# Three stages of a graph kernel: two engine orders with fewer lags, and weights brought one stage ahead

## The chip, the cores and the metric

The kernel runs on one core of a Trainium2 chip. The metric is the device time of one execution in microseconds (us), taken as the median of several executions. Engines are named as in the profile: PE is TensorE (PEld its weight loads), DVE is VectorE, ACT is ScalarE, POOL is GpSimd, SP is SyncE, which here only issues transfers.

## The reference

The reference is four graph layers on 50,000 nodes of 128 values and 25,000 edges that are sorted by their target `dst`. Each layer reads `h = relu(layernorm(x))` and adds its result to `x`. Two of them matter here, the second and the fourth:

```python
# layer 1
m = relu(concat(h[src], h[dst]) @ W_edge + b_edge)
neigh = segment_sum(m, dst)
x = x + relu(((1 + eps) * h + neigh) @ W1 + b1) @ W2 + b2
# layer 3
W = (ssp(edge_attr @ mlp_w1 + mlp_b1) @ mlp_w2 + mlp_b2) * 0.5 * (cos(edge_weight * pi / 6) + 1)
agg = segment_sum((h @ lin1_w)[src] * W, dst)
x = x + ssp(agg @ lin2_w + lin2_b) @ lin_w + lin_b        # ssp(v) = softplus(v) - log 2
```

## The kernel before, in words

The program is a row of stages. Each stage is a `Block` in which every engine has its own instruction stream, and all engines meet at the end of a stage. Edges are worked on in chunks of 512 (four tiles of 128 by 128); there are 49 such chunks, `n = s.echunks`. Three stages are touched.

- **`edge_update`** (L1831, tiles named `update_`): the second layer for the nodes that have edges. SP brings the node rows `xh`; DVE adds the edge sums to them (`sums`, `rest`); PE turns the result (`turn`), multiplies by `w1` (`up`), ACT takes it (`take`, `relu`), PE multiplies by `w2` (`down`), DVE adds the stream and takes the moments for the next norm (`finish`, `coefs`), ACT applies the norm (`root`, `apply`), and POOL scatters the 4 tiles of the chunk to HBM (`scatter_rows`, L1440).
- **`filter_messages`** (L2586, tiles named `edge_`): the messages of the last layer. POOL gathers the source rows (`gather_rows`, L1433), SP brings the edge attributes. Two branches meet: attributes (PE `turn_attr`, ACT `take_attr`, PE `project_attr`, ACT `magnitude`, `decay`, `logarithm`, DVE `soften`, PE `filt`) and rows (DVE `move`, `measure`, `moments`, ACT `spread_log`, `spread`, DVE `cut`, `cut_shift`, ACT `apply`, PE `turn_h`, ACT `take_h`, PE `project_h`, ACT `take_rows`). DVE multiplies the two (`product`), PE turns the product back (`back`), and DVE adds it to the running sum (`add`: 4 instructions, each waiting for the one before).
- **`last_update`** (L2833, tiles again named `update_`): the last layer's update for these nodes, built like `edge_update`: DVE `sums`, PE `turn`, ACT `take`, PE `up`, DVE `take`, ACT `soft` (three functions), DVE `result`, PE `down`, DVE `finish`, POOL scatters 4 tiles.

`each_phases(engine, n, phases, ring)` writes the order on each engine: in step c the engine runs its phases in the order of the list, and a phase with lag i works on chunk c - i. So the list is at once the order within a step and the number of steps by which a phase comes late. The first steps (a multiple of the ring of 4, as many as the largest lag needs) are written out, then a loop runs 4 steps per turn, then the last steps are written out. After the last chunk the largest lag is the number of steps that still have to be run. Waits are on counters: every phase waits for its inputs and for its output buffer (rings of 2 or 4).

A chunk is the same amount of work at any lag. `sent(...)` in `finish` and `apply` waits until the scatter of the chunk 4 earlier has landed.

Before their first chunk, the two update stages bring their weights (SP: 4 transfers in `edge_update` at L1853 to L1857, 6 in `last_update` at L2855 to L2860), and `last_update` then makes a split bias on DVE (L2883 to L2890).

## Time and profile before

| | us |
|---|---|
| median of 3 runs (5415.86 to 5418.18) | 5417.05 |
| the profiled execution | 5408.91 |
| its span, first to last instruction | 5407.1 |
| `edge_update`, first transfer to last scatter | 3564.12 to 3852.32 |
| `filter_messages`, first gather to last sum | 4802.61 to 5112.0 |
| `last_update`, first instruction to last scatter | 5114.41 to 5396.36 |

Busy over the whole span: DVE 71%, PE 66%, ACT 55%, POOL 53%. Those are means over some twenty stages with different bounds, so for this change only the three stretches above are read. Times of instructions in the profile count from the start of the span; "idle before <-X" is what ended the engine's idle time in front of an instruction.

### The profile page before, as it was taken

To read this page: it belongs to the slowest core of one execution; us is meant where nothing else is said; L and a number is where in the kernel's file an instruction comes from. 1 tells how busy PE (TensorE), PEld (TensorE's weight loads), DVE (VectorE), ACT (ScalarE), POOL (GpSimd) and SP (SyncE) were. 2 spreads that over 40 slices of the span, in tenths; PEclk is the share of its full clock that TensorE was granted. 3 is DMA by queue.
4 is the path that set the end of the run, shared out by engine and by line. 5 is a ranking of instruction groups with operands and counts; after the bars stand their busy time and mean duration, and the time that the engine had idled before them with its cause. 6 is when DMAs were issued, how large, how long until landed. Compare 5 with 4: busy or idle time off the path is not lost. (4 is left out here: it accounts for less than half of the span.)

```text
span 5407.1 us, 93488 instructions
## 1 busy us (share of the span) xinstructions
PE 3586.8 (66%) x18936; PEld 2415.0 (45%) x18936; DVE 3824.1 (71%) x15144; ACT 2993.3 (55%) x8824; POOL 2890.1 (53%) x2795
## 2 busy tenths in 40 slices
PE   6688533999998988999977677756100024447764
PEld 5546411899997763444445455533100001124442
DVE  7788655999997982222268688788488877748763
ACT  8816300555554664554579566655366655559752
POOL 0027676566665663222200677747777745477377
PEclk9999755999999999999999899988555556669986
DMA  8802211111112873333389899965222224332122
GB/s 281 292 22 53 40 50 42 30 31 31 31 31 82 222 194 84 93 91 90 92 319 399 272 315 314 305 196 185 87 76 75 76 87 125 108 99 68 41 88 66
DMA packets 511248, 700.29 MB, mean 130 GB/s; under 512 B 127092, under 2 KB 286324, under 8 KB 511064
## 3 DMA queue, kind: packets, MB, share of 16 engines
q1 hardware_dynamic: 420120, 552.71, 32.2%
q0 software_dynamic: 90944, 145.77, 9.6%
q14 instruction: 147, 1.20, 0.1%
q8 instruction: 37, 0.61, 0.0%
HBM read 385.67 MB, written 326.86 MB: 132 GB/s over the span
## 5 line engine op out<-in xcount | busy, mean ns | idle before, releaser
L1402 ACT ACTIVATE mlp_g<-mlp_psG,mlp_b 128x512 f32<-128x512 f32 x392 | 269.3, 687 | 333.1 <-PE mlp_psG L1378 332.7
L1417 DVE SCALAR_TENSOR_TENSOR mlp_u<-mlp_psU,mlp_b,mlp_t 128x512 f32<-128x512 f32 x98 | 73.6, 751 | 532.3 <-PE mlp_psU L1384 532.3
L1433 POOL DMA_INDIRECT mlp_attr_rows<-in_edge_attr,dst_edge x196 | 195.2, 996 | 458.8 <-DMA attr_sorted<-mlp_attr_rows 419.8
L1433 POOL DMA_INDIRECT edge_from_rows<-normed_stream,edge_twice x196 | 211.3, 1078 | 366.7 <-DVE edge_twice L1714 307.2
L1049 POOL DMA_INDIRECT attend_hs<-normed,attend_gidx x196 | 275.7, 1407 | 220.2 <-ACT attend_gidx L1131 188.3
L1197 PE MATMUL attend_psM<-ident,attend_prod 128*128 128x128 f32 x3136 | 382.3, 275 | 0.8 <-DVE attend_prod L1119 0.8
L2538 PE MATMUL fold_psF<-dst_through,ones 128*128 128x1 f32 x2 | 0.6, 347 | 573.8 <-PEq L142 573.8
L1197 PEld LDWEIGHTS attend_psM<-ident,attend_prod 128*128 128x128 f32 x3136 | 375.2, 192 | 3.6 <-DVE attend_prod L1119 1.4
L1378 PE MATMUL mlp_psG<-mlp_t,mlp_w 128*128 128x512 f32 x784 | 355.3, 596 | 12.8 <-ACT mlp_t L1396 12.8
L1384 PE MATMUL mlp_psU<-mlp_g,mlp_w 128*128 128x512 f32 x784 | 352.3, 592 | 0.0
L1440 POOL DMA_INDIRECT out<-fold_y,dst_last x196 | 194.2, 991 | 221.3 <-ACT fold_y L2506 171.0
L1440 POOL DMA_INDIRECT normed<-update_h,dst_last x196 | 204.5, 1043 | 114.9 <-ACT update_h L722 60.4
L2538 PEld LDWEIGHTS fold_psF<-dst_through,ones 128*128 128x128 f32 x2 | 0.5, 310 | 574.0 <-issue 574.0
L1057 POOL DMA_INDIRECT attended<-attend_y,attend_sidx x196 | 213.9, 1091 | 76.0 <-issue 57.0
L1440 POOL DMA_INDIRECT rec_dst<-dst_sort_recs,moments_place x196 | 191.4, 977 | 108.4 <-issue 74.6
L1076 DVE TENSOR_TENSOR attend_prod<-attend_qvk 128x1024 f32<-128x1024 f32 x196 | 238.0, 1214 | 10.7 <-ACT attend_qvk L1146 10.6
L1440 POOL DMA_INDIRECT out<-update_y,dst_last x196 | 198.5, 1013 | 83.8 <-issue 58.8
L1119 DVE TENSOR_TENSOR attend_prod<-attend_prob,attend_qvk 128x1024 f32<-128x1024 f32 x196 | 238.6, 1218 | 2.4 <-PE attend_psM L1197 2.2
L1378 PEld LDWEIGHTS mlp_psG<-mlp_t,mlp_w 128*128 128x128 f32 x784 | 149.9, 191 | 201.9 <-issue 199.6
L1433 POOL DMA_INDIRECT edge_rows<-normed_stream,dst_key x196 | 205.0, 1046 | 59.7 <-issue 59.7
L1433 POOL DMA_INDIRECT edge_rows<-out,dst_other x196 | 203.9, 1041 | 59.6 <-issue 57.1
L1081 DVE TENSOR_REDUCE attend_score<-attend_prod 128x64 f32<-128x1024 f32 x196 | 234.7, 1197 | 0.1
(590 smaller groups left out, 12864.7 us busy)
## 6 DMA issues: line engine op xcount, KB each, us to landing
normed_stream<-norm_xh SPq DMA_DIRECT2D x98, 512.0 KB, 4.6
edge_xh<-normed_stream SPq DMA_DIRECT2D x196, 256.0 KB, 5.8
norm_xin<-in_x SPq DMA_DIRECT2D x194, 256.0 KB
normed<-norm_h SPq DMA_DIRECT2D x98, 256.0 KB, 3.2
attended<-norm_y SPq DMA_DIRECT2D x98, 256.0 KB, 3.4
moments_y<-attended SPq DMA_DIRECT2D x98, 256.0 KB
mlp_out<-moments_turned SPq DMA_DIRECT2D x98, 256.0 KB
mlp_y<-mlp_out SPq DMA_DIRECT2D x98, 256.0 KB
```

Of the source, the lines that this page charges most:

```text
L1049: pool.indirect_dma_start(out=hs[:, u, :], out_offset=None, in_=H, in_offset=bass.IndirectOffsetOnAxis(ap=gidx[:, u:u + 1], axis=0), bound ...
L1057: pool.indirect_dma_start(out=Y, out_offset=bass.IndirectOffsetOnAxis(ap=sidx[:, u:u + 1], axis=0), in_=y[:, u, :], in_offset=None, bounds ...
L1076: nc.vector.tensor_tensor(prod[:, u % 2].rearrange("p (h g d) -> p h g d", h=HEADS, g=HEADS), q4, k4, ALU.mult).then_inc(prod_done, 1)
L1081: nc.vector.tensor_reduce(score[:, u % (2 * G), :], prod[:, u % 2].rearrange("p (a d) -> p a d", d=DH), AX.X, ALU.add).then_inc(score_done, 1)
L1119: nc.vector.tensor_tensor(prod2[:, u % 2].rearrange("p g (h d) -> p g h d", h=HEADS), p4, v4, ALU.mult).then_inc(mix_done, 1)
L1197: last = nc.tensor.matmul(psM[v][:], prod2[:, v, g, :], k.ident[:], start=g == 0, stop=g == HEADS - 1)
L1378: nc.tensor.matmul(psG[m][:], w1[:, m * P:(m + 1) * P], t[:, u, :], start=True, stop=True).then_inc(G_ps, 1)
L1384: last = nc.tensor.matmul(psU[u % 2][:], w2[:, m, :], g[:, u % 2, m, :], start=m == 0, stop=m == M - 1)
L1402: nc.scalar.activation(g[:, u % 2, m, :], psG[m][:], ACT.Gelu, bias=b1[:, m:m + 1]).then_inc(G_sb, 1)
L1417: nc.vector.scalar_tensor_tensor(u_sb[:, u, :], psU[u % 2][:], b2[:], t[:, u, :], ALU.add, ALU.add).then_inc(U_sb, 1)
L1433: pool.indirect_dma_start(out=dst, out_offset=None, in_=table, in_offset=bass.IndirectOffsetOnAxis(ap=idx, axis=0), bounds_check=bound, oo ...
L1440: pool.indirect_dma_start(out=table, out_offset=bass.IndirectOffsetOnAxis(ap=idx, axis=0), in_=src, in_offset=None, bounds_check=bound, oo ...
```

## The change

It does four things.

1. In `edge_update` and `last_update` the weights are no longer brought. `edge_messages`, the stage ahead of the first, keeps what it had brought already (`layer`), and `filter_messages`, ahead of the second, brings `last_update`'s weights and makes its split bias (`ends`).
2. ACT in `edge_update` runs `apply` right behind `root`, ahead of `take` and `relu`.
3. In `filter_messages` the lags of PE, ACT and DVE are cut, the largest from 10 to 7, and the order within a step is another.
4. In `last_update` the largest lag is cut from 8 to 6.

```diff
+class LayerWeights:
+        self.w1, self.w2, self.b1, self.eps1 = sb("w1", [P, D]), sb("w2", [P, D]), sb("b1", [P, 1]), sb("eps1", [P, 1])
 def edge_messages(...)
+        w1, plain_w1, w2, b1, eps1 = st.sb("w1", [P, D]), layer.w1, layer.w2, layer.b1, layer.eps1
-                nc.vector.tensor_scalar(w1[:], w1[:], eps1[:], None, ALU.mult).then_inc(eps_done, 1)
+                nc.vector.tensor_scalar(w1[:], plain_w1[:], eps1[:], None, ALU.mult).then_inc(eps_done, 1)
 def edge_update(...)
-                sp.dma_start(w1[:], L1["W1"][:, :]).then_inc(weights, 16)
-                sp.dma_start(w2[:], L1["W2"][:, :]).then_inc(weights, 16)
-                sp.dma_start(b1[:], column(L1["b1"])).then_inc(weights, 16)
-                    sp.dma_start(eps1[:], L1["eps"].rearrange("(a b) -> a b", a=1).broadcast_to([P, 1])).then_inc(weights, 16)
-                dve.wait_ge(weights, 16 * 4)
-                nc.vector.tensor_scalar(eps1[:], eps1[:], 1.0, None, ALU.add).then_inc(eps_done, 1)
-                each_phases(act, n, [(4, root), (1, take), (2, relu), (4, apply)], R)
+                each_phases(act, n, [(4, root), (4, apply), (1, take), (2, relu)], R)
 def filter_messages(...)
+                for dst, src in ((ends.w1, L3["lin2_w"][:, :]), (ends.w2, L3["lin_w"][:, :]), (ends.b1, column(L3["lin2_b"]))):
+                    sp.dma_start(dst[:], src).then_inc(ends_got, 16)
+                sp.wait_ge(blank, 3)
+                for i in range(3):
+                    sp.dma_start(bias[32 * i:32 * i + 1, :], row(L3["lin_b"])).then_inc(biases, 16)
+                pool.memset(bias[:], 0.0).then_inc(blank, 1)
+                pool.memset(bias16[:], 0.0).then_inc(blank, 1)
+                pool.memset(ends.ones16[:], 1.0).then_inc(blank, 1)
-                each_phases(act, n, [(5, take_h), (7, take_rows), (1, take_attr), (1, spread_log), (3, magnitude), (3, decay), (1, spread),
-                                     (3, apply), (3, logarithm)], R)
+                each_phases(act, n, [(1, take_attr), (1, spread_log), (3, take_h), (3, magnitude), (3, decay), (1, spread), (4, take_rows),
+                                     (2, apply), (3, logarithm)], R)
+                dve.wait_ge(blank, 3)
+                dve.wait_ge(biases, 48)
+                for i in range(3):
+                    one = slice(32 * i, 32 * i + 1)
+                    last = nc.vector.tensor_tensor(bias[one, :], bias[one, :], still_rows[one, :], ALU.subtract)
+                last.then_inc(widened, 1)
+                dve.wait_ge(widened, 1)
+                split_bias(nc, dve, halved, bias, rest, bias16)
+                nc.vector.tensor_copy(ends.wide16[:], bias16[:, 0:1, :].broadcast_to([P, J, D])).then_inc(widened, 1)
-                each_phases(dve, n, [(10, add), (8, product), (2, cut), (0, move), (2, cut_shift), (4, soften), (0, measure),
+                each_phases(dve, n, [(7, add), (2, cut), (0, move), (2, cut_shift), (5, product), (4, soften), (0, measure),
                                      (0, moments)], R)
-                each_phases(pe, n, [(4, turn_h), (6, project_h), (7, filt), (9, back), (2, project_attr), (0, turn_attr)], R)
+                each_phases(pe, n, [(5, filt), (3, turn_h), (4, project_h), (6, back), (2, project_attr), (0, turn_attr)], R)
 def last_update(...)
...
-                dve.wait_ge(weights, 48)
-                each_phases(dve, n, [(4, take), (0, sums), (6, result), (8, finish)], R)
+                each_phases(dve, n, [(3, take), (0, sums), (4, result), (6, finish)], R)
-                each_phases(act, n, [(2, take), (5, soft)], R)
+                each_phases(act, n, [(1, take), (3, soft)], R)
-                pe.wait_ge(weights, 48)
-                pe.wait_ge(widened, 2)
-                each_phases(pe, n, [(1, turn), (3, up), (7, down)], R)
+                each_phases(pe, n, [(1, turn), (2, up), (5, down)], R)
```

In `last_update` all that stood ahead of the first phase on SP, POOL and DVE is gone: the six transfers, the three memsets and the making of the bias.

The order of the instructions shows it at three places. First ACT in `edge_update`, step 4, the first one with an `apply`. Before:

```order
L707 ACTIVATE update_ln_std<-update_ln_mv,eps_col 128x4
L1921 COPY update_rT<-update_psT 128x512
L1926 ACTIVATE update_a<-update_psA,update_b 128x512
L722 ACTIVATE update_h<-update_x,update_ln_bias,update_ln_scale 128x128 x4
L707 ACTIVATE update_ln_std<-update_ln_mv,eps_col 128x4
```

and now:

```order
L707 ACTIVATE update_ln_std<-update_ln_mv,eps_col 128x4
L722 ACTIVATE update_h<-update_x,update_ln_bias,update_ln_scale 128x128 x4
L1918 COPY update_rT<-update_psT 128x512
L1923 ACTIVATE update_a<-update_psA,layer_b 128x512
L707 ACTIVATE update_ln_std<-update_ln_mv,eps_col 128x4
```

The four `update_h` (`apply`) of a chunk moved ahead of the copy from `psT` (`take`) and of `update_a` (`relu`).

Second PE in `filter_messages`, one full step near the end of the stage. Before:

```order
L2804 MATMUL edge_psH<-ident,edge_hin 128x128 x4
L2815 MATMUL edge_psL<-edge_hT,edge_lin 128x512
L2820 MATMUL edge_psW<-edge_soft,edge_w 128x512
L67 REGISTER_ALU
L2826 MATMUL edge_psR<-ident,edge_msg 128x128 x4
L2810 MATMUL edge_psV<-edge_aT,edge_w 128x512
L67 REGISTER_ALU
L2797 MATMUL edge_psA<-ident,edge_attr 128x128 x4
```

and now:

```order
L2847 MATMUL edge_psW<-edge_soft,edge_w 128x512
L2831 MATMUL edge_psH<-ident,edge_hin 128x128 x4
L2842 MATMUL edge_psL<-edge_hT,edge_lin 128x512
L67 REGISTER_ALU
L2853 MATMUL edge_psR<-ident,edge_msg 128x128 x4
L2837 MATMUL edge_psV<-edge_aT,edge_w 128x512
L67 REGISTER_ALU
L2824 MATMUL edge_psA<-ident,edge_attr 128x128 x4
```

`psW` (`filt`) moved from the third place of the step to the first.

Third DVE at the head of `last_update`, behind the end of the stage ahead of it. Before:

```order
L2784 COPY carry<-edge_psA 128x128
L2617 UNCONDITIONAL_BRANCH
L2880 UNCONDITIONAL_BRANCH
L2886 TENSOR_TENSOR update_bias<-update_bias,still_rows 1x128 x3
...
L2890 COPY update_wide<-update_bias 128x512
L1821 SCALAR_TENSOR_TENSOR update_total<-carry,dst_first,edges 128x128 x16
L2569 TENSOR_SCALAR update_ssp_v<-update_psA,update_b 128x512
L1821 SCALAR_TENSOR_TENSOR update_total<-carry,dst_first,edges 128x128 x4
```

and now:

```order
L2810 COPY carry<-edge_psA 128x128
L2624 UNCONDITIONAL_BRANCH
L2894 UNCONDITIONAL_BRANCH
L1830 SCALAR_TENSOR_TENSOR update_total<-carry,dst_first,edges 128x128 x12
L2564 TENSOR_SCALAR update_ssp_v<-update_psA,last_b 128x512
L1830 SCALAR_TENSOR_TENSOR update_total<-carry,dst_first,edges 128x128 x4
L2564 TENSOR_SCALAR update_ssp_v<-update_psA,last_b 128x512
L1830 SCALAR_TENSOR_TENSOR update_total<-carry,dst_first,edges 128x128 x4
```

The making of the bias is gone from here, and three chunks of sums instead of four stand ahead of the first `update_ssp_v` (`take`).

## Rows read from the trace of the kernel before

**Rows 1.** Timeline of edge_update, head and end: start, duration, engine, line, operation [idle before]
```profile
3564.12 0.38 SPq L1853 DMA_DIRECT2D update_w<-in_L_gnn_W  x1
3565.96 14.81 SPq L1861 DMA_DIRECT2D update_xh<-own_rows  x5
3570.70 0.75 DVE L1896 SCALAR_TENSOR_TENSOR update_rst<-update_xh,update_eps,update_total 128x512 f32<-128x512 f32 x1 [0.49 <-DMA update_xh<-own_rows]
3583.71 0.16 DVE L716 SCALAR_TENSOR_TENSOR update_ln_bias<-update_ln_mv,update_ln_scale 128x4 f32<-128x4 f32 x1
3585.83 0.58 ACT L1921 COPY update_rT<-update_psT 128x512 f32<-128x512 f32 x1 [2.36 <-PE update_psT L1941]
3586.89 1.64 ACT L722 ACTIVATE update_h<-update_x,update_ln_bias,update_ln_scale 128x128 f32<-128x128 f32 x4
3589.40 1.14 POOL L1440 DMA_INDIRECT normed<-update_h,dst_last  x1 [55.49 <-ACT update_h L722]
3852.32 0.97 POOL L1440 DMA_INDIRECT normed<-update_h,dst_last  x1 [0.30 <-issue]
```
**Rows 2.** Groups by line, POOL in edge_update: busy us, mean ns | idle before
```profile
L1440 POOL DMA_INDIRECT normed<-update_h,dst_last x196 | 204.5, 1043 | 114.9 <-ACT update_h L722 60.4 <-issue 53.9 <-DMA normed<-update_h,dst_last 0.6
```
**Rows 3.** Timeline, head of filter_messages
```profile
4804.69 15.53 SPq L2631 DMA_DIRECT2D edge_attr<-attr_sorted  x16
4809.22 0.69 DVE L2733 TENSOR_TENSOR edge_moved<-edge_rows,still_rows 128x512 f32<-128x512 f32 x1 [1.66 <-DMA edge_rows<-out,dst_other]
4814.29 0.69 DVE L2733 TENSOR_TENSOR edge_moved<-edge_rows,still_rows 128x512 f32<-128x512 f32 x1 [2.94 <-DMA edge_rows<-out,dst_other]
```
**Rows 4.** Busy time of each engine in the middle of filter_messages
```profile
core 0: us, PE busy (x) PEld busy (x) DVE busy (x) ACT busy (x) POOL busy (x), PEclk, DMA share, GB/s
4830.00:5060.00 230.00, 170.62 (x710) 96.60 (x711) 182.48 (x671) 209.22 (x487) 177.91 (x172) 0.97 0.27 67
```
**Rows 5.** Timeline, middle of filter_messages
```profile
4930.58 0.69 DVE L2733 TENSOR_TENSOR edge_moved<-edge_rows,still_rows 128x512 f32<-128x512 f32 x1
4947.17 0.75 DVE L2772 SCALAR_TENSOR_TENSOR edge_msg<-edge_psW,edge_b,edge_hl 128x512 f32<-128x512 f32 x1 [0.24 <-DVE edges L2778]
4947.91 0.69 DVE L2733 TENSOR_TENSOR edge_moved<-edge_rows,still_rows 128x512 f32<-128x512 f32 x1
4953.37 0.68 DVE L2733 TENSOR_TENSOR edge_moved<-edge_rows,still_rows 128x512 f32<-128x512 f32 x1
```
**Rows 6.** Timeline, end of filter_messages: the last move, then sums
```profile
5077.64 0.68 DVE L2733 TENSOR_TENSOR edge_moved<-edge_rows,still_rows 128x512 f32<-128x512 f32 x1
5099.85 1.50 DVE L2778 SCALAR_TENSOR_TENSOR edges<-edges,dst_same,edge_psR 128x128 f32<-128x128 f32 x4
5107.65 1.50 DVE L2778 SCALAR_TENSOR_TENSOR edges<-edges,dst_same,edge_psR 128x128 f32<-128x128 f32 x4
5110.49 1.50 DVE L2778 SCALAR_TENSOR_TENSOR edges<-edges,dst_same,edge_psR 128x128 f32<-128x128 f32 x4 [1.34 <-PE edge_psR L2826]
```
**Rows 7.** Timeline, head and end of last_update
```profile
5114.42 0.20 POOL L2869 MEMSET update_bias<- 128x128 f32 x1 [48.46 <-POOLq L142]
5117.70 0.87 DVE L2886 TENSOR_TENSOR update_bias<-update_bias,still_rows 1x128 f32<-1x128 f32 x3 [4.47 <-DMA update_bias<-in_L_gnn_lin_b]
5121.07 2.18 DVE L1821 SCALAR_TENSOR_TENSOR update_total<-carry,dst_first,edges 128x128 f32<-128x128 f32 x8
5125.57 1.91 PE L2942 MATMUL update_psA<-update_sT,update_w 128*128 128x512 f32 x2
5137.88 0.68 DVE L2909 TENSOR_TENSOR update_y<-update_psB,update_xin 128x512 f32<-128x512 f32 x1
5139.43 2.35 POOL L1440 DMA_INDIRECT out<-update_y,dst_last  x1 [24.41 <-DVE update_y L2909]
5396.36 0.97 POOL L1440 DMA_INDIRECT out<-update_y,dst_last  x1 [0.30 <-issue]
```
**Rows 8.** Groups by line, POOL in last_update
```profile
L1440 POOL DMA_INDIRECT out<-update_y,dst_last x196 | 198.5, 1013 | 83.8 <-issue 58.8 <-DVE update_y L2909 24.4 <-DMA out<-update_y,dst_last 0.6
```

More of the change, by code:

```diff
@@ L1828, in tile_rows, with edge_update @@
     return table.rearrange("(p t) d -> p t d", p=P)[:, bass.ds(c * J, J), :]
-def edge_update(nc, k, s, plan, L1, H, own, kept_rows, edges, carry, still_rows):
+def edge_update(nc, k, s, plan, layer, H, own, kept_rows, edges, carry, still_rows):
     with Stage(nc, "update1") as st:
@@ L1852, in _ @@
             def _(sp):
-                sp.dma_start(w1[:], L1["W1"][:, :]).then_inc(weights, 16)
-                sp.dma_start(w2[:], L1["W2"][:, :]).then_inc(weights, 16)
-                sp.dma_start(b1[:], column(L1["b1"])).then_inc(weights, 16)
-                with nc.allow_non_contiguous_dma("one value to all partitions"):
-                    sp.dma_start(eps1[:], L1["eps"].rearrange("(a b) -> a b", a=1).broadcast_to([P, 1])).then_inc(weights, 16)
                 def load(c, u):
@@ L2614, in filter_messages @@
             st.sem(v) for v in ("chain", "zeroed", "carried", "taken", "turns", "cos_done", "sin_done", "shift_ps", "shifted", "stepped"))
+        bias, rest, bias16 = st.sb("bias", [P, D]), st.sb("rest", [P, D]), st.sb("bias16", [P, 2, D], BF16)
+        blank, biases, halved, widened, ends_got = (st.sem(v) for v in ("blank", "biases", "halved", "widened", "ends_got"))
         n = s.echunks
@@ L2827, in back, with last_update @@
                     last.then_inc(R_ps, 1)
[L2828 removed]
+                each_phases(pe, n, [(5, filt), (3, turn_h), (4, project_h), (6, back), (2, project_attr), (0, turn_attr)], R)
                 pe.wait_ge(chain, n * J)
                 nc.tensor.matmul(psA[:, 0:D], plan.carry[:], edges[:, s.T * D:], start=True, stop=True).then_inc(carried, 1)
[L2833 removed]
+def last_update(nc, k, s, plan, stream, out, edges, carry, ends):
     with Stage(nc, "update3") as st:
@@ L2854, in _ @@
             def _(sp):
-                sp.dma_start(w1[:], L3["lin2_w"][:, :]).then_inc(weights, 16)
-                sp.dma_start(w2[:], L3["lin_w"][:, :]).then_inc(weights, 16)
-                sp.dma_start(b1[:], column(L3["lin2_b"])).then_inc(weights, 16)
-                sp.wait_ge(blank, 3)
-                for i in range(3):
-                    sp.dma_start(bias[32 * i:32 * i + 1, :], row(L3["lin_b"])).then_inc(biases, 16)
                 def load(c, u):
@@ L2881, in _ @@
             def _(dve):
-                dve.wait_ge(blank, 3)
-                dve.wait_ge(biases, 48)
-                for i in range(3):
-                    one = slice(32 * i, 32 * i + 1)
-                    last = nc.vector.tensor_tensor(bias[one, :], bias[one, :], still_rows[one, :], ALU.subtract)
-                last.then_inc(widened, 1)
-                dve.wait_ge(widened, 1)
-                done = split_bias(nc, dve, halved, bias, rest, bias16)
-                nc.vector.tensor_copy(wide16[:], bias16[:, 0:1, :].broadcast_to([P, J, D])).then_inc(widened, 1)
-                dve.wait_ge(weights, 48)
                 def sums(c, u):
@@ L2985, in program @@
         second_norm(nc, k, s, a["x"], t["U"], t["XH"], shift_rows, coefs[2], coefs[3])
-        edge_messages(nc, k, s, dst_plan, L1, t["XH"], t["H"], t["out"], t["own"], edges, carry, still_rows)
-        edge_update(nc, k, s, dst_plan, L1, t["H"], t["own"], t["kept"], edges, carry, still_rows)
+        with ExitStack() as inner:
+            layer = LayerWeights(inner, nc)
+            edge_messages(nc, k, s, dst_plan, L1, t["XH"], t["H"], t["out"], t["own"], edges, carry, still_rows, layer)
+            edge_update(nc, k, s, dst_plan, layer, t["H"], t["own"], t["kept"], edges, carry, still_rows)
         with ExitStack() as inner:
@@ L2993, in program @@
             hyperbolic_results(nc, k, s, dst_plan, t["out"], t["kept"], t["stream"], edges, late, norms, lengths, t["Y"])
-        filter_messages(nc, k, s, dst_plan, L3, t["attr"], t["out"], edges, carry, still_rows)
-        last_update(nc, k, s, dst_plan, L3, t["stream"], t["out"], edges, carry, still_rows)
+        ends = LastWeights(stack, nc)
+        filter_messages(nc, k, s, dst_plan, L3, t["attr"], t["out"], edges, carry, still_rows, ends)
+        last_update(nc, k, s, dst_plan, t["stream"], t["out"], edges, carry, ends)
 def tables(nc, s):
```

42 lines of the change are left out of this document (21 added, 21 removed).

## The prediction

> **What bounds the kernel now.** I read the groups by line first, stage by stage, then the windows of each engine, and last the timeline at the heads and ends of the stages, since a lag is paid there and not in the middle.
>
> In `edge_update` the row of POOL's scatters is the one to look at [rows 2]: 196 of them, 1043 ns each, and nearly all of the idle time is "issue" (53.9 us, about 0.3 each), apart from the wait for the very first one. From the first scatter to the last, 3589.40 to 3852.32 [rows 1], POOL waits for nobody. `last_update` reads the same [rows 8]: 1013 ns each, 58.8 us of issue, one wait of 24.4 us ahead of the first, then 5139.43 to 5396.36 without a pause [rows 7]. **So in both update stages only one thing counts: when the first scatter starts.** Anything that changes later is hidden behind POOL.
>
> `filter_messages` is different. In its middle [rows 4] ACT is busy 209 of 230 us, DVE 182, POOL 178, PE 171, which by the shares points at ACT. The timeline says DVE: from one `move` to the next are 5.46 us (4947.91 to 4953.37 [rows 5]), and in that step no DVE instruction waits for another engine; the idle 21% are the gaps between dependent small instructions and the four chained adds. Over a whole turn of the loop of four steps it is 22.79 us (4930.58 to 4953.37), 0.95 over 4 x 5.46: about 0.24 twice for a product that waits for `psW` (the second row of that group, [rows 5]) and about 0.48 for the turn of the loop itself. At its head the stage hangs on the gathers instead (both moves wait for `edge_rows` [rows 3]), and at its end it is a chain over all engines: from the last `move` at 5077.64 to the last sum at 5110.49 + 1.50 are 34.35 us [rows 6].
>
> **The change part by part.** Sums are made against the profiled execution, 5408.91 us (span 5407.1); the median of the runs shown is 8.1 us above it, and I carry my difference over to the median.
>
> *edge_update, weights.* Four transfers leave the head of SP's queue. They take 3564.12 to 3565.96, 1.84 us, and the first `rest` waits for the load behind them (0.49 <-DMA at 3570.70) [rows 1]. DVE's wait for the weights and its one small add go too, ahead of that same load. Gain 1.84; the low end is 0, if the load lands no sooner, the high end is the same 1.84.
>
> *edge_update, apply ahead of take.* The first `apply` can start when its coefficients are there, 3583.71 + 0.16 = 3583.87. It started at 3586.89, since the copy at 3585.83 ahead of it waited for PE, and `relu` came behind that [rows 1]. Gain 3.0. What is late next: `take` and `relu` of each step now stand behind 1.64 us of `apply`, so the following chunks come some 0.7 later than they would. POOL needs a chunk every 5.4 us ((3852.32 - 3589.40) / 195 x 4), and chunk 1 has a margin of about 2 us, chunk 2 about 0.7. I take 2.7 of the 3.0, ends 0 and 3.0. Later `apply` waits for a landed scatter and `take`, `relu` wait behind it; POOL then has more than two chunks in front of it, so that costs nothing while it has them; if it had none, each step would cost up to those 0.7.
>
> *Stage ahead of it.* `edge_messages` writes the scaled `w1` into another tile. Same instructions: 0, behind its own transfers.
>
> *filter_messages, head.* POOL makes three memsets (the first takes 0.20 [rows 7]) ahead of the gathers: +0.6, and it is on the path, as the gathers are. SP gets six more transfers ahead of the attribute loads at 4804.69: at 0.46 each (1.84 / 4) they go to 4807.5, and the biases need about 1.1 more (in `last_update` DVE started at 5117.70 behind the last of them). DVE then makes the bias, 5117.70 to 5121.07, 3.4 us [rows 7]. The first `move` goes from 4809.22 to about 4812. The cover is the gather: the second `move` sat idle 2.94 us ahead of 4814.29 for its rows [rows 3]. So 0; without that cover +2.8. The attribute branch is put back by the same 2.8, and has idle of its own at the head.
>
> *filter_messages, middle.* `filt` is now first in PE's step, `product` later in DVE's, so the two waits of 0.24 for `psW` should go; the loop's turn stays. DVE's step stays 5.46. I put the new order on a time line of one step: PE reaches `filt` 1.0 after DVE's step begins and `product` is due at 3.1; ACT reaches `take_h` about when `turn_h` is done, and its own step is 5.2 (209.22 / 230 of 5.7). No wait closes a ring longer than 5.46. The loop covers 9 turns instead of 8. 22.3 instead of 22.79 per turn over the 34 chunks that do not hang on the gathers: -2.7 after rounding for the ends. Ends: 0, and -6 if DVE's loop turn is hidden too.
>
> *filter_messages, end.* Seven steps instead of ten follow the last chunk. The largest term, and it has three readings. A mean step of the drain is 32.85 / 10 = 3.3, so three are -9.9. But the steps at its start carry ACT's long `apply` and cannot be dropped; those at its end do little: three pitches from 5099.85 to 5107.65 are 7.80 [rows 6]. Walking the new order by the row durations, step by step from the last `move`, I come to 26.6 us in place of 34.35, -7.75, the same as dropping three short ones. The other end: if the seven left all cost what the first five do ((5099.85 - 5077.64) / 5 = 4.4), it is 31.1 + 1.5 = 32.6, -1.8.
>
> *last_update, head.* All between 5114.42 and 5121.07 in front of the first `sums` leaves: -6.65 [rows 7]. ACT's table load and the first stream load run beside the first sums. This one has hardly a lower end.
>
> *last_update, lags.* The first `finish` comes in step 6 instead of 8. Eight steps took 5121.07 to 5137.88, 2.10 each. Two dropped would be -4.2; but chunk 0 has to go through the same eleven instructions, at the low clock at first (two `psA` matmuls take 1.91 us at 5125.57), and each remaining step holds more, so the low end is 0. In my walk `psA` starts one transposition sooner (-1.1) and the steps behind it give -0.8: -1.9.
>
> A rule that speaks against this part: in the middle of both update stages a scatter takes 0.97 at its shortest and 1013 and 1043 ns in the mean [rows 8, 2]. By the Trainium skill, SBUF — State Buffer, section Who interferes with whom, a VectorE instruction with two SBUF inputs takes a read port that it shares with GpSimd, and the one that comes second is fully blocked. The trace agrees as far as both means lie above 0.97; by that rule a DVE that falls in otherwise with POOL could lengthen POOL's part. For the pitch of the scatters I take 0, as each chunk keeps its DVE instructions.
>
> **Sum:** edge_update -1.84 - 2.7 = -4.5; filter +0.6 - 2.7 - 7.75 = -9.85; last_update -6.65 - 1.9 = -8.55. Together **-22.9 us**: 5386.0 for a profiled execution like this one, **5394.1** as a median, 0.42% less. Faster or slower by over 0.2%, 10.8 us, is about what a measurement of this kernel can tell from no change.
>
> **The rivals.**
>
> *A, heads land on the path.* The 2.8 of the filter's head is not covered, the middle saves nothing, and ACT's reorder gives back what it gains. For it: ACT's share of 91%, and margins of 0.7 in `edge_update`. Against: 2.94 of idle at 4814.29. -22.9 + 2.8 + 2.7 + 2.7 = -14.7: 5402.4.
>
> *B, POOL loses what its start wins.* The two update stages hang on the pitch of scatters, now 1.35 and 1.32 us. If one more scatter per chunk were lengthened by 0.3, it would be 49 x 0.3 = 14.7 in each. In both: -22.9 + 29.4 = +6.5, 5423.6; in one: 5408.8. Both within 0.2%. For it: the means above 0.97. Against: no DVE instruction is added in those middles. The rule of the Trainium skill named above, SBUF — State Buffer, is the one that would bring this case.
>
> *C, slower: a one-lag handover holds ACT.* `turn_h` now comes one step behind `apply` and stands behind `filt` on PE; `take_h` is third in ACT's step. If PE reaches `turn_h` late, ACT, the busiest engine, idles in each step for `filt` (1.0), `turn_h` (0.65) and two handovers (0.1 each), about 1.9, less the 0.6 that it has to spare: a step of 5.2 + 1.3 = 6.5 against 5.7 now, over 49 chunks +39. Then -22.9 + 2.7 + 39 = +18.8: 5435.9. It decides from a handover wait of about 1.1 us per step. Against: PE is busy 171 of 230.
>
> *D, the change does nothing:* the drain is set by what DVE has left to do, and not by the number of steps. Then it gives -1.8 there and -17 in all, 5400. It still counts as faster and lies within the range.
>
> **How the numbers follow.** Forecast 0.70, A 0.12, D 0.08, B 0.07, C 0.03. Forecast, D and A lie under 5406.2, the bound for faster, A closely: with some of its chance lost to scatter of the medians, faster is 0.87. Same is 0.10 (B and the rest of A), slower 0.03. The bounds: all high ends together (-4.8; +0.6 - 6 - 9.9; -6.65 - 4.2) give -31; low ends that can come together give A. With A in it, and with executions that scatter by a few us, the range is 5386 to 5404.
>
> **What would show it.** In the profile after: first scatter of `edge_update` 4.5 us nearer to the stage's start (25.3 behind its first transfer before, about 20.8 from the stage's start now); the second `move` of the filter still waiting for its gather; no DVE product waiting for `psW`, and turns of four steps of 22.3; 26.6 us from the last `move` to the last sum's end; the first `sums` of `last_update` at its very start and the first scatter 16.5 behind it in place of 25.0; scatter means near 1043 and 1013 ns. Wrong it would be if the four-step turn of the filter grew over 22.8, if the means of the scatters rose by over 20 ns (4 us per stage), or if POOL waited for `update_h` or `update_y` behind its first chunk.

## The result, and the profile after

The changed kernel takes 5392.72 us (median of 7 runs, 5387.24 to 5397.51); the kernel before, run beside it, 5409.71 (7 runs, 5406.23 to 5418.18). The ratio is 0.9962, with a 95% interval of 0.9952 to 0.9972: 15 to 26 us less (17 between the medians). The forecast was -22.9 us, 0.42% less, inside that interval. As a time it was 5394.1, and that is near 5392.72 by luck in part: it was counted from the median of three runs of the kernel before, 5417.05, and from the 5409.71 of all seven the same -22.9 would give 5386.8. The profiled executions are 5408.91 before and 5393.57 after, 15.3 us apart; of that the touched stretches give -21.4, and the untouched ones +6.1. `edge_update` starts 4.4 us later in the profile after (its first transfer at 3568.55 against 3564.12), and in the other kernels below it starts anywhere from 3560.8 to 3568.7, whatever they change. So I measure each stage from its own start: `edge_update` from its first transfer, `filter_messages` from its first memset (4800.51 before, 4801.26 after), `last_update` from its first instruction.

**edge_update.** Timeline of the changed kernel, the rows that answer to [rows 1] and [rows 2] (start, duration, engine, line, operation, idle before), and its scatters as a group:

```profile
3568.55 19.60 SPq L1864 DMA_DIRECT2D update_xh<-own_rows  x6
3573.19 0.75 DVE L1895 SCALAR_TENSOR_TENSOR update_rst<-update_xh,layer_eps,update_total 128x512 f32<-128x512 f32 x1 [3.46 <-DMA update_xh<-own_rows]
3585.98 0.16 DVE L716 SCALAR_TENSOR_TENSOR update_ln_bias<-update_ln_mv,update_ln_scale 128x4 f32<-128x4 f32 x1
3586.18 1.65 ACT L722 ACTIVATE update_h<-update_x,update_ln_bias,update_ln_scale 128x128 f32<-128x128 f32 x4 [0.44 <-DVE update_ln_bias L716]
3588.10 0.58 ACT L1918 COPY update_rT<-update_psT 128x512 f32<-128x512 f32 x1 [0.27 <-PE update_psT L1936]
3588.70 1.02 POOL L1440 DMA_INDIRECT normed<-update_h,dst_last  x1 [49.92 <-ACT update_h L722]
...
L1440 POOL DMA_INDIRECT normed<-update_h,dst_last x196 | 204.2, 1042 | 109.3 <-issue 56.4 <-ACT update_h L722 52.4 <-DMA normed<-update_h,dst_last 0.6
```

The load is the first thing on SP's queue, the first `rest` comes 4.64 behind the stage's start (6.58 before), and `apply` starts 0.2 behind the start of its coefficients, with the copy behind it. First scatter: 20.15 behind the start, 25.28 before. The scatters keep their 1042 ns.

**filter_messages, head.** The same for POOL and DVE, against [rows 3]:

```profile
4801.26 0.20 POOL L2653 MEMSET edge_w<- 128x128 f32 x1 [9.29 <-POOLq L142]
...
4804.13 1.05 POOL L1433 DMA_INDIRECT edge_rows<-out,dst_other  x1 [0.16 <-issue]
...
4808.83 0.90 DVE L2750 TENSOR_TENSOR edge_bias<-edge_bias,still_rows 1x128 f32<-1x128 f32 x3 [0.42 <-DMA edge_bias<-in_L_gnn_lin_b]
...
4812.50 0.68 DVE L2759 TENSOR_TENSOR edge_moved<-edge_rows,still_rows 128x512 f32<-128x512 f32 x1
...
4816.11 0.69 DVE L2759 TENSOR_TENSOR edge_moved<-edge_rows,still_rows 128x512 f32<-128x512 f32 x1 [1.49 <-DMA edge_rows<-out,dst_other]
```

The bias work puts the first `move` back, from 8.71 to 11.24 behind the stage's start, and the second still waits 1.49 us for its rows.

**Its middle.** The window of [rows 4] and the timeline of [rows 5], with the last chained add, `cut`, `move` and the product:

```profile
4830.00:5060.00 230.00, 178.35 (x714) 96.46 (x714) 185.55 (x669) 207.02 (x482) 178.21 (x171) 0.95 0.29 66
```

```profile
4944.66 0.69 DVE L2759 TENSOR_TENSOR edge_moved<-edge_rows,still_rows 128x512 f32<-128x512 f32 x1
...
4955.40 0.35 DVE L2804 SCALAR_TENSOR_TENSOR edges<-edges,dst_same,edge_psR 128x128 f32 x1 [0.18 <-DVE edges L2804]
4955.89 0.16 DVE L2780 TENSOR_TENSOR edge_cut_scale<-edge_scale,edge_cosine 128x4 f32<-128x4 f32 x1
4956.00 0.69 DVE L2759 TENSOR_TENSOR edge_moved<-edge_rows,still_rows 128x512 f32<-128x512 f32 x1
4956.61 0.15 DVE L2785 SCALAR_TENSOR_TENSOR edge_cut_bias<-edge_mv,edge_cut_scale 128x4 f32<-128x4 f32 x1
4956.68 0.74 DVE L2798 SCALAR_TENSOR_TENSOR edge_msg<-edge_psW,edge_b,edge_hl 128x512 f32<-128x512 f32 x1
...
4961.62 0.69 DVE L2759 TENSOR_TENSOR edge_moved<-edge_rows,still_rows 128x512 f32<-128x512 f32 x1
...
4967.77 0.16 DVE L2780 TENSOR_TENSOR edge_cut_scale<-edge_scale,edge_cosine 128x4 f32<-128x4 f32 x1 [0.34 <-DVE edges L2804]
4967.99 0.69 DVE L2759 TENSOR_TENSOR edge_moved<-edge_rows,still_rows 128x512 f32<-128x512 f32 x1
```

Here the forecast missed. No product waits, but the step is 5.62 (4956.00 to 4961.62) where it was 5.46, and the turn of four is 23.33 (4944.66 to 4967.99) where it was 22.79 and 22.3 was forecast. The 0.34 of idle stands now at `cut`, with the last add as its releaser. The prediction had named a turn over 22.8 as a sign of being wrong, and this is one.

**Its end, and last_update.** Timeline, against [rows 6] and [rows 7], and the group of [rows 8]:

```profile
5083.18 0.69 DVE L2759 TENSOR_TENSOR edge_moved<-edge_rows,still_rows 128x512 f32<-128x512 f32 x1
...
5101.93 1.49 DVE L2804 SCALAR_TENSOR_TENSOR edges<-edges,dst_same,edge_psR 128x128 f32<-128x128 f32 x4
...
5106.70 1.50 DVE L2804 SCALAR_TENSOR_TENSOR edges<-edges,dst_same,edge_psR 128x128 f32<-128x128 f32 x4 [0.97 <-PE edge_psR L2853]
...
5110.69 2.19 DVE L1830 SCALAR_TENSOR_TENSOR update_total<-carry,dst_first,edges 128x128 f32<-128x128 f32 x8 [1.25 <-PEq L142]
...
5124.75 0.68 DVE L2912 TENSOR_TENSOR update_y<-update_psB,update_xin 128x512 f32<-128x512 f32 x1
...
5126.29 1.02 POOL L1440 DMA_INDIRECT out<-update_y,dst_last  x1 [57.70 <-DVE update_y L2912]
...
5381.09 0.97 POOL L1440 DMA_INDIRECT out<-update_y,dst_last  x1 [0.30 <-issue]
...
L1440 POOL DMA_INDIRECT out<-update_y,dst_last x196 | 196.3, 1002 | 117.2 <-issue 58.8 <-DVE update_y L2912 57.7 <-DMA out<-update_y,dst_last 0.6
```

From the last `move` to the last sum's end, the drain of the stage, are 25.02 us (34.35 before). `last_update` starts with its sums; its first scatter is 15.64 behind the stage's start at 5110.65 (25.02 before), and from there to the last are 254.80 (256.93).

By stage, after less before:

| stretch | forecast | measured |
|---|---|---|
| `edge_update`, start to first scatter | -4.5 | -5.1 |
| its scatters | 0 | -0.3 |
| `filter_messages`, start to tenth `move` | +0.6 | -0.9 |
| tenth to last `move` (39 steps) | -2.7 | **+5.7** |
| last `move` to last sum's end | -7.75 | -9.3 |
| `last_update`, start to first scatter | -8.55 | -9.4 |
| its scatters | 0 | -2.1 |

### The profile page after: what moved, and what is told of

Read it like the earlier page. It is cut to its first block and busy times, and to the rows that moved or that the text cites. A ratio compares the mean times of both kernels' runs of the same rounds, so it can differ in the third digit from the quotient of the medians.

```text
span 5391.8 us, 93501 instructions
## 1 busy us (share of the span) xinstructions
PE 3587.2 (67%) x18936; PEld 2417.0 (45%) x18936; DVE 3830.4 (71%) x15143; ACT 2993.7 (56%) x8824; POOL 2893.5 (54%) x2795
## 5 line engine op out<-in xcount | busy, mean ns | idle before, releaser
L1440 POOL DMA_INDIRECT normed<-update_h,dst_last x196 | 204.2, 1042 | 109.3 <-issue 56.4
L1440 POOL DMA_INDIRECT out<-update_y,dst_last x196 | 196.3, 1002 | 117.2 <-issue 58.8
```

Source lines behind the costliest of these rows:

```text
L1440: pool.indirect_dma_start(out=table, out_offset=bass.IndirectOffsetOnAxis(ap=idx, axis=0), in_=src, in_offset=None, bounds_check=bound, oo ...
```

## The experiments

Two theories for the middle. **Theory 1:** DVE's step is longer since the 0.16 us `cut` now stands directly behind the last chained add. **Theory 2:** the closer handovers between the engines stretch it. All stages are read from their own starts.

### Product behind the adds again

The changed kernel, one list other:

```diff
-[(7, add), (2, cut), (0, move), (2, cut_shift), (5, product), (4, soften), (0, measure), (0, moments)]
+[(7, add), (6, product), (2, cut), (0, move), (2, cut_shift), (4, soften), (0, measure), (0, moments)]
```

> The changed kernel, with VectorE's product again directly behind the chained adds, one chunk further back (lag 6 instead of 5; TensorE's and ScalarE's lists as in the changed kernel, the number of steps of the drain too). Theory 1 (the place of cut: a 0.16 us instruction directly behind the last chained add shows its fetch and its wait, 0.49 from add to cut where add to product was 0.38, and 0.04 more from cut to move): the middle step of the filter falls from 5.62 to 5.46, the turn of four steps from 23.34 to 22.8 or less, 49 x 0.14 = about 6.5 us less than the changed kernel, so about 5386. Theory 2 (the closer handovers between engines, or more overlap with PE, ACT and the gathers, stretch the step): step stays 5.6, time same as the changed kernel within 1.5 us.

Measured: ratio to the kernel before 0.9965 (0.9951 to 0.9978), no different from the changed kernel's as a whole, so the 6.5 us less did not show in the time. Of the 3.2 us that the filter gains below, the profiled execution is 2.1 longer at places that are the same in both kernels: 0.8 in the head of `edge_update`, 0.5 in that of `last_update` and 0.85 among its scatters. In the trace the step is 5.46 to 5.47 again and the turn 22.85; the tenth to the last `move` take 221.0 us, 224.9 in the changed kernel. The filter, from its start to the end of `carry`, takes 304.99 us where the changed kernel took 308.18; its drain is 1.3 longer. Timeline of DVE in this run:

```profile
4992.79 0.75 DVE L2798 SCALAR_TENSOR_TENSOR edge_msg<-edge_psW,edge_b,edge_hl 128x512 f32<-128x512 f32 x1 [0.24 <-DVE edges L2804]
...
4997.88 0.35 DVE L2804 SCALAR_TENSOR_TENSOR edges<-edges,dst_same,edge_psR 128x128 f32 x1 [0.18 <-DVE edges L2804]
4998.26 0.75 DVE L2798 SCALAR_TENSOR_TENSOR edge_msg<-edge_psW,edge_b,edge_hl 128x512 f32<-128x512 f32 x1
4998.93 0.15 DVE L2780 TENSOR_TENSOR edge_cut_scale<-edge_scale,edge_cosine 128x4 f32<-128x4 f32 x1
4998.99 0.69 DVE L2759 TENSOR_TENSOR edge_moved<-edge_rows,still_rows 128x512 f32<-128x512 f32 x1
```

From add to product are 0.38, where from add to `cut` were 0.49; from `cut` to `move` 0.06 in place of 0.11. PE's and ACT's lists are those of the changed kernel, so theory 2 falls for the step, but for the one handover of `filt` to `product`, which has a step more here; the next run changes no lag at all. And the 0.24 of idle is back at the product, though `filt` now runs a step ahead of it: it is not `psW` that the product waits for.

### Cut behind the adds, in the kernel before

```diff
-[(10, add), (8, product), (2, cut), (0, move), ...
+[(10, add), (2, cut), (8, product), (0, move), ...
```

> The kernel before, with two entries of VectorE's list in the filter exchanged: cut ahead of product, so cut stands directly behind the last chained add; all lags as before. Theory 1 (place of cut): step 5.46 becomes 5.57 to 5.62 and the turn of four 22.79 becomes 23.2 to 23.4, 49 steps +5 to +7 us. Theory 2 (closer handovers, contention): no lag is changed, so 5.46 and 22.79 stay and the time is that of the kernel before.

Measured: ratio 1.0022 (1.0012 to 1.0031), 12 us slower; turn of four 23.68 (6.39, 5.88, 5.65, 5.76), tenth to last `move` 228.1 in place of 219.2, so 8.9 of it lie there. No lag is changed, so the place of `cut` alone does it, and more than I had expected (+0.9 a turn, not +0.6). Timeline of DVE:

```profile
4994.76 0.16 DVE L2754 TENSOR_TENSOR edge_cut_scale<-edge_scale,edge_cosine 128x4 f32<-128x4 f32 x1 [0.34 <-ACT edge_scale L2663]
4994.98 0.75 DVE L2772 SCALAR_TENSOR_TENSOR edge_msg<-edge_psW,edge_b,edge_hl 128x512 f32<-128x512 f32 x1
...
5000.06 0.35 DVE L2778 SCALAR_TENSOR_TENSOR edges<-edges,dst_same,edge_psR 128x128 f32 x1 [0.18 <-DVE edges L2778]
5000.64 0.16 DVE L2754 TENSOR_TENSOR edge_cut_scale<-edge_scale,edge_cosine 128x4 f32<-128x4 f32 x1 [0.24 <-DVE edges L2778]
```

The waits of 0.24 and 0.34 are in front of whatever stands behind the last add. The releaser named at the 0.34 is ACT's `scale` here and DVE's own add in the changed kernel (4967.77 above), for the same idle time.

### Each half of the change alone

`weights_only` is the changed kernel with all seven lists of the kernel before; `orders_only` is the kernel before with all seven lists of the changed one (those of the diff above).

> The changed kernel with all orders and lags of the kernel before: only the weights and the bias are brought ahead. My forecast of its parts: edge_update's first scatter 1.84 sooner (about 23.4 behind the stage's start; 25.3 before, 20.15 in the changed kernel), filter's first gather +0.77 as in the changed kernel and its middle turn 22.79 as before, its drain 34.35 as before, last_update's first scatter 18.4 behind its start (25.02 - 6.65). In all -1.84 +0.77 -6.65 = -7.7 us against before. Rival (the filter's head is on the path): the second move comes 2.8 later relative to the stage's start and all moves behind it too, so -5 in all.

> The kernel before with all orders and lags of the changed kernel: nothing is brought ahead. edge_update's first scatter 3.3 sooner (-5.13 measured in all, less 1.84), filter: middle turn 23.34, drain 25.0 instead of 34.35, last_update's first scatter 2.7 sooner (9.37 - 6.65). If the parts add up, the sum is the rest of what the changed kernel gained: -3.3 +5.5 -9.35 -2.7 = about -10 us against before. Rival (the 23.34 comes from the bias work and the six transfers ahead of the loop, which shift SP against POOL): the turn stays 22.8 here and the gain is about -15.

Measured: weights 0.9992 (0.9983 to 1.0001), orders 0.9978 (0.9969 to 0.9987); together -0.30%, beside -0.38% for both at once, with intervals that overlap. The orders were expected at -10 us and the weights at -7.7; -0.22% are 12 us, and -0.08% are 4, with an interval that holds the -7.7 as well as no change. By stage, from the traces:

| us | before | weights | orders | both |
|---|---|---|---|---|
| `edge_update`, start to first scatter | 25.28 | 23.13 | 20.61 | 20.15 |
| filter, start to first gather | 2.10 | 2.87 | 2.10 | 2.87 |
| to second `move` | 13.78 | 14.86 | 13.87 | 14.85 |
| to tenth `move` | 57.92 | 57.89 | 55.80 | 56.99 |
| tenth to last `move` | 219.21 | 217.78 | 223.99 | 224.93 |
| drain | 34.35 | 34.38 | 25.38 | 25.02 |
| end of `carry` to first scatter | 26.20 | 19.55 | 23.26 | 16.85 |
| scatters of `last_update` | 256.93 | 256.64 | 254.78 | 254.80 |

The longer middle and the shorter drain come with the orders alone, so the bias and the transfers at the head are not what makes them. The head of `last_update` splits into -6.65 for the weights and -2.9 for the lags. The turn is 22.79 with the weights alone and 23.23 with the orders alone. Rows that differ by a microsecond or two are single draws: the tenth `move` stands at 55.8 to 57.9 in the five traces with the filter's head as it was, and at 56.4 to 57.9 in the six with the bias made there.

`edge_update` needs a word, since its head scatters. The kernel before has 25.28 in its own profile, but 23.38 in `cut_behind_add`, which has the same code there. PE is the difference: in the first the eight `psB` matmuls take 2.08 us, in the second 1.16, and the next instruction of DVE, which needs them, waits 2.63 instead of 3.55. The granted clock is 0.50 of full speed over these matmuls in the first (3577.6 to 3579.7) and 1.00 in the second (3582.3 to 3583.5); it is at the lower level, 0.50, from the stage's start to there in the first, and rises between 3580 and 3582 in the second. Timeline of PE, of before and of `cut_behind_add`:

```profile
3577.61 2.08 PE L1953 MATMUL update_psB<-update_w,update_a 128*128 128x128 f32 x8 [1.26 <-ACT update_a L1926]
```

```profile
3582.34 1.16 PE L1953 MATMUL update_psB<-update_w,update_a 128*128 128x128 f32 x8 [1.26 <-ACT update_a L1926]
```

Compared within a kind, the weights give 25.28 - 23.13 = 2.15 (`psB` long in both) and the order 23.13 - 20.15 = 2.98 (long) or 23.38 - 20.61 = 2.77 (short). The landing of the first load scatters too, so all eleven traces together say it better. PE's first transposition starts 7.20 to 7.59 us behind the stage's start in the five that bring the weights there and 5.39 to 6.15 in the six that do not: 1.7 between the means. From it to the first scatter are 17.8 us with the old order and 14.8 with the new one where `psB` is long, 15.8 and 13.4 where it is short: the order is worth 3.0 or 2.4.

### The bias split twice

```diff
                 split_bias(nc, dve, halved, bias, rest, bias16)
+                split_bias(nc, dve, halved_again, bias, rest, bias16)
```

> The changed kernel with the splitting of the bias done twice in the filter's head (six more small VectorE instructions in a chain, the same result, about 2.7 us). It was costed at nothing since the second move waits for its gather anyway; 1.49 us of that wait is left in the changed kernel. Cover theory: the first move comes 2.7 later than 11.24 behind the stage's start, the second 2.7 - 1.5 = 1.2 later than 14.85, and the tenth at the same 57 as before. Rival (the head is on the path): all moves come 2.7 later, the tenth at 59.7.

Measured, in the trace of its one execution: first `move` 13.79 behind the stage's start (11.24), second 15.82 (14.85), tenth 57.12 (56.99). Of 2.5 us of added work 1.0 reached the second `move` and 0.1 the tenth. The cover holds, and even twice the work left no trace at the tenth `move` that is clear of the scatter named above.

### The wait behind the last add taken away

Each add waited behind itself, also behind the fourth. Now each waits ahead of itself for the one in front; what runs stays the same.

```diff
-                    for q in range(J):
-                        ch.link(nc.vector.scalar_tensor_tensor(...))
+                def link(q):
+                    def one(c, u):
...
+                        after(dve, chain, c * J + q)
+                        nc.vector.scalar_tensor_tensor(...).then_inc(chain, 1)
-[(7, add), (2, cut), (0, move), ...
+[(7, link(0)), (7, link(1)), (7, link(2)), (7, link(3)), (2, cut), (0, move), ...
```

> The changed kernel; in the filter each of the four chained adds now waits for the one in front of it just ahead of itself, instead of being followed by that wait. Between the adds that is the same; behind the last one cut no longer waits. Theory 1a (what stands behind the last add pays for its completion, 0.49 from add to cut against 0.35 of the add itself, and 0.34 in the step of the loop's turn): the middle step falls from 5.62 to 5.46 - 5.5, the turn of four steps from 23.34 to 22.6 - 22.8; 49 x 0.15 = -7 us in the filter against the changed kernel. Theory 1b (not the wait but the fetch of a small instruction behind a short one costs it): step stays 5.62, the turn loses at most the 0.3 of the loop's turn.

> The kernel before with its own orders and lags; in the filter each chained add waits for the one in front of it ahead of itself, so the product behind the last add no longer waits for it. Theory W (the two waits of 0.24 per turn that the prediction put down to psW are the completion of the last add): they go, the middle step falls from 5.46 to about 5.3 - 5.4 and the turn from 22.79 to 21.9 - 22.2, -6 to -9 us in the filter. Theory P (the product waits for psW, as the prediction read it): the waits of 0.24 stay with psW as the releaser, the turn stays at 22.6 - 22.8 and the time is that of the kernel before within 2 us.

Measured: in the changed kernel, ratio 0.9957 (0.9943 to 0.9971) to before, which the time does not tell from the 0.9962 of the changed kernel itself; so what follows is read from the traces: step 5.42, turn 22.48 (5.42, 5.43, 6.10, 5.53), filter 301.35 us instead of 308.18. In the kernel before, ratio 0.9994 (0.9985 to 1.0004), which is not told from no change either, while its trace has a turn of 22.21 (5.90, 5.48, 5.42, 5.41) and a filter of 304.94 instead of 312.72. The first is timeline of DVE in `late_wait`, the second the product's group over 4830 to 5060 in `before_late_wait`, busy, mean and idle:

```profile
4964.56 0.35 DVE L2804 SCALAR_TENSOR_TENSOR edges<-edges,dst_same,edge_psR 128x128 f32 x1 [0.18 <-DVE edges L2804]
4964.82 0.15 DVE L2779 TENSOR_TENSOR edge_cut_scale<-edge_scale,edge_cosine 128x4 f32<-128x4 f32 x1
4964.89 0.69 DVE L2758 TENSOR_TENSOR edge_moved<-edge_rows,still_rows 128x512 f32<-128x512 f32 x1
```

```profile
L2771 DVE SCALAR_TENSOR_TENSOR edge_msg<-edge_psW,edge_b,edge_hl 128x512 f32<-128x512 f32 x38 | 28.3, 744 | 0.0
```

From the last add to `cut` are 0.26 instead of 0.49, and from `cut` to `move` 0.07 instead of 0.11: the next instruction starts before the add has ended. In the next step the first add comes 0.08 later behind the moments, so 0.19 of a step is gained in all. The waits of the product that the prediction put down to `psW` are gone in the kernel before, with PE's list as it was: theory W. Why the wait behind the last add costs the product 0.38 from start to start in two steps of a turn and 0.58 in the other two, the one behind the loop's turn and the next, no run shows. What is left in the turn is 0.48 in the one kernel and 0.68 in the other, in the step of the loop's turn, and 0.06 and 0.11 in the step behind it.

Of a semaphore's price the Trainium skill, VectorE: DVE Perf Modes, section The DRAIN you can't avoid, says from a measurement of its own that one after each operation "costs nothing extra here". In this list it is not so: a wait behind an add of 0.35 us costs the next instruction 0.12 to 0.23 (0.38 or 0.49 from start to start against 0.26).

### The adds apart

```diff
-[(7, add), (2, cut), (0, move), (2, cut_shift), (5, product), (4, soften), (0, measure), (0, moments)]
+[(7, link(0)), (2, cut), (0, move), (7, link(1)), (2, cut_shift), (5, product), (7, link(2)), (4, soften), (7, link(3)), (0, measure), (0, moments)]
```

> As the run before, and the four adds stand apart in VectorE's list with other phases between them, so their completions are covered: add 0, cut, move, add 1, cut_shift, product, add 2, soften, add 3, stats, moments; lags as in the changed kernel. If VectorE's in-order list with its gaps of 0.18 is what sets the filter's step, three gaps and the wait behind the last add go, 3 x 0.18 + 0.16 = 0.7, until the next limit: ScalarE's 5.2 per step or POOL's gathers at 1.29 to 1.36 each, 5.2 to 5.4. So step 5.2 to 5.4, the turn 21 to 21.6, and about 39 x 0.45 = -17 us against the changed kernel, 5376. Rival: the handovers through psR (back waits for the last add, now at the end of the step) close a ring longer than that, and the step does not fall below 5.6: same as the changed kernel.

> The kernel before with its own lags (ten steps of drain), and the four adds apart in VectorE's list with other phases between them. If the middle hangs on VectorE's list alone, step 5.2 as in links_apart, set by the gathers at 1.30 each, and the last move as far behind the stage's start as there (260 to 262). What the change's parts are then worth is seen against links_apart: drain about 9 us, the two heads about 14, edge_update about 5: links_apart 20 to 24 us faster than this. Rival (the shorter handovers of the changed kernel only pay with VectorE's list as it was, or the old ones keep the step over 5.2): the difference is under 15, or the last move comes after 265.

Measured: `links_apart` 5371.74 us, ratio 0.9937 (0.9923 to 0.9950) to the kernel before, the fastest kernel here; its interval ends below that of the changed kernel. From the traces: step 5.2, tenth to last `move` 203.1 us, filter 290.22, 18.0 less than in the changed kernel. With the lags of the kernel before it is 0.9978 (0.9969 to 0.9987): the last `move` at 262.44 behind the start (260.65 there), drain 37.09 (28.40). So DVE's list was the bound of the middle, and with it gone, the change's shorter lags and early weights are still worth 0.41% between the two ratios, about 22 us (some 14 to 31 by their intervals; 20 to 24 was expected). In `links_apart`, a `move`, then the window and POOL's group over 4830 to 5060:

```profile
4969.80 0.72 DVE L2758 TENSOR_TENSOR edge_moved<-edge_rows,still_rows 128x512 f32<-128x512 f32 x1 [0.49 <-DMA edge_rows<-out,dst_other]
```

```profile
4830.00:5060.00 230.00, 184.85 (x783) 98.39 (x784) 193.20 (x738) 223.25 (x523) 174.46 (x174) 0.99 0.30 69
```

```profile
L1433 POOL DMA_INDIRECT edge_rows<-out,dst_other x174 | 174.6, 1004 | 53.0 <-issue 52.1 <-DVE edge_moved L2758 0.9
```

The `move` waits for its rows now, and POOL does nothing but gather: 1.30 us from one gather to the next, 4 x 1.30 = 5.2. ACT is full as well: 223.25 of 230 us here, and 99.28 of 100 from 4900 to 5000. So the gathers pace the step by their pitch, but whether faster gathers would help, with ACT at the same 5.2, no run shows. The drain costs 3.4 more than in the changed kernel (28.40 against 25.02): PE's `back` waits 0.4 to 1.7 us for an add in all seven steps of it, in the changed kernel only in the last two; the fourth add now comes at the end of a step.

## Why the prediction was right or wrong

**edge_update, weights and order: right.** -1.84 and -2.7 were forecast; -1.7 and, by the level of the clock over `psB`, -3.0 or -2.4 were measured over all traces. That rows 1 hold one draw of a head that scatters by 1.9 was not in the working.

**Filter, head: right in its mechanism.** The three memsets cost 0.77 up to the first gather (forecast 0.6). The bias work is covered, as forecast. Whether the 0.77 is still there at the tenth `move` cannot be said: the -0.9 of the table lies within the 2 us by which that `move` scatters.

**Filter, middle: wrong, by 8.4 us and in sign.** Two sentences of the working failed. "The two waits of 0.24 for `psW` should go": they were never for `psW`. The releaser named was PE in one step and DVE's own adds in the next ([rows 5] shows the second), and I took PE's for both. The first stands here, in timeline of the kernel before:

```profile
4940.86 0.35 DVE L2778 SCALAR_TENSOR_TENSOR edges<-edges,dst_same,edge_psR 128x128 f32 x1 [0.18 <-DVE edges L2778]
4941.44 0.75 DVE L2772 SCALAR_TENSOR_TENSOR edge_msg<-edge_psW,edge_b,edge_hl 128x512 f32<-128x512 f32 x1 [0.24 <-PE edge_psW L2820]
```

They come from the wait for the last chained add, shown by `cut_behind_add` (they move to `cut`), by `product_behind_add` (they stay, with `psW` a step old) and by `before_late_wait` (they go, with PE's list unchanged). "DVE's step stays 5.46": it became 5.62, with `cut` in place of `product` behind the adds. The sum counted which instructions DVE runs, and the same ones run; what it left out is that the price of a wait depends on what stands behind it. That it is the place is shown; that it is the shortness of `cut` (0.16 us against 0.75) is my reading of it, and no other instruction was tried there. The turn grew by 0.54, which over 39 steps is 5.3 of the 5.7. And the -2.7 does not follow from its own terms: 0.49 less for each of 34 / 4 turns is -4.2, or -3.7 with the ninth turn of the loop.

**Filter, end: right in its mechanism, undersized.** -7.75 forecast, -9.3 measured, -9.0 with the orders alone. The alternative of three mean steps, -9.9, was closer than my walk. Rival D, that the drain is set by DVE's remaining work, is out.

**last_update: right.** -6.65 for the head came out as 6.65. The lags were forecast at -1.9 and gave -2.9. Among the scatters, where nothing was forecast, the profiles differ by 2.1, and most of that is not the change's: the first scatter lasted 2.35 us before [rows 7] and 1.02 after, but 2.34 again in `product_behind_add` and `late_wait`, which have the changed `last_update`. Where the first scatter is alike, the new lags are worth about 1 (254.70 to 254.89 against 255.79 where it is short, 255.65 and 256.39 against 256.64 to 257.09 where it is long).

**The rivals.** A: no, the heads are covered; its sum of -14.7 would have fitted the profile's -15.3 by chance, as the difference lay in the middle. B: the scatters' means went from 1043 and 1013 to 1042 and 1002 ns, so the scatters were not lengthened on the whole. C: its wait is there, smaller than it needed (0.38 to 0.52 us in the four steps of one turn), and ACT takes it without loss: `product_behind_add` waits nearly as much and has a step of 5.46. ACT's group for `take_h` over 4830 to 5060, of the changed kernel and of `product_behind_add` (in the kernel before its idle time is 0.0):

```profile
L2690 ACT COPY edge_hT<-edge_psH 128x512 f32<-128x512 f32 x40 | 23.1, 579 | 14.6 <-PE edge_psH L2831 14.5
```

```profile
L2690 ACT COPY edge_hT<-edge_psH 128x512 f32<-128x512 f32 x40 | 23.3, 582 | 13.2 <-PE edge_psH L2831 13.0
```

D: out, as said above.

The total of -22.9 stood because the +8.4 of the middle was mostly paid back elsewhere: -0.9 in `edge_update`, -1.5 at the filter's head, -1.6 in its drain and -3.0 in `last_update`. About half of it, the 1.6 of the drain and 2 in `last_update`, is the change's own; the rest lies within the scatter of single profiles. That is luck with the remainders, not a confirmation of the working.

## What to carry to other kernels

In a list of an in-order engine, put a wait ahead of the instruction that needs it and not behind the one that causes it, and something independent between; moving the waits ahead and the four dependent adds of 0.35 us apart was worth more here (18 us) than the whole change in that stage (4.5 us). Fewer lags paid here in the drain and at the head of `last_update`, not in the middle, so price them there, and price the new order in the middle by who stands behind whom, not by the count of instructions. A releaser is the event that came last among several; if the same idle time shows different releasers in different steps, look for a cause that is common to all of them.

## What the runs showed that I had not expected

A gather is lengthened when it starts while `move` runs; a `move` that starts while a gather runs keeps its 0.69 to 0.71 us, and the gather its 1.00. POOL and DVE in the changed kernel, two turns of the middle:

```profile
4983.80 0.99 POOL L1433 DMA_INDIRECT edge_rows<-out,dst_other  x1 [0.30 <-issue]
4985.10 1.41 POOL L1433 DMA_INDIRECT edge_rows<-out,dst_other  x1 [0.30 <-issue]
...
4990.71 1.00 POOL L1433 DMA_INDIRECT edge_rows<-out,dst_other  x1 [0.30 <-issue]
```

```profile
4984.95 0.69 DVE L2759 TENSOR_TENSOR edge_moved<-edge_rows,still_rows 128x512 f32<-128x512 f32 x1
...
4991.32 0.69 DVE L2759 TENSOR_TENSOR edge_moved<-edge_rows,still_rows 128x512 f32<-128x512 f32 x1
```

The gather at 4985.10 starts 0.15 into a `move` and lasts 1.41; the one at 4990.71 has a `move` start 0.61 into it and lasts 1.00. So it is with the 170 gathers that start from 4830 to 5060: those that start 0.13 to 0.43 into a `move` last 1.44 down to 1.13 us, the less the nearer they start to its end, and all others 0.99 to 1.01. By the Trainium skill, SBUF — State Buffer, section Who interferes with whom, a VectorE instruction with two SBUF inputs and a GpSimd instruction that reads SBUF share one read interface; the trace agrees, with 0.41 us as the price of coming second. In `links_apart`, where nearly every `move` starts when a gather has landed, the mean gather over 4830 to 5060 is 1004 ns, in the changed kernel 1050.

The head of `edge_update` differs by 1.9 us between executions of the same code there: 25.28 in the kernel before and 25.19 in `before_late_wait`, 23.38 in `cut_behind_add` and 23.26 in `before_links_apart`. In all four `psB` goes with it: 2.08 us in the first two and 1.16 in the others, the lower or the higher of the two levels of PE's clock. Why the clock rises before `psB` in some executions and behind it in others was not tried, nor why the first scatter of `last_update` takes 2.35 us in some kernels and 1.02 in others, nor why the step behind the loop's turn is 5.73 in the changed kernel and 5.62 in `orders_only` and `bias_twice`.
